# Attention with heads: seven PSUM banks for the scores, in places of three and four

## The diff under test

The scores get seven PSUM banks. A round (period) has seven units in two places, three banks and four banks; a batch's 48 units take seven rounds, the last of 3 + 3 units. ScalarE's activation covers three or four banks, 14 of them a batch. `probs` becomes a ring of three rounds of seven units. The number of mixing steps in a round follows from which exponentials of earlier rounds exist: 3, 3, 4, 4, 3, 3 in rounds two to seven and 4 in the first round of the next batch. There is no bank for `misc` alone: it is the seventh bank of the scores, which a batch's last round leaves free. The projection of batch b-1 is issued there, after the scores of batch b's last round; VectorE adds it at the start of its next pass, and the scores of the second place wait for that add.

```diff
-SPAN = 3
-ORDER_IN_SLOT = ((0, 0), (1, 0), (0, 1), (1, 1), (2, 0), (2, 1))
-SLOTS = UNITS // SPAN
-NP = 6
+PLACES = ((0, 3), (3, 4))
+RING = 7
+PERIODS = -(-UNITS // RING)
+SLOTS = PERIODS * len(PLACES)
+NP = 3
+ORDER_IN_SLOT = ((0, 0), (1, 0), (0, 1), (1, 1), (2, 0), (3, 0), (2, 1), (3, 1))
+
+def slot_units(s):
+    first, size = PLACES[s % len(PLACES)]
+    first += s // len(PLACES) * RING
+    return range(first, min(first + size, UNITS))
+
+def slot_of(u):
+    return next(s for s in range(SLOTS) if u in slot_units(s))
+
+def mixable(i):
+    return sum(slot_of(GROUPS * (x // PAIRS) + 2 + x % PAIRS) < i * len(PLACES) for x in range(PAIRS * KT))
...
-        probs = c.sb("probs", [128, NP, SPAN * GQ])
+        probs = c.sb("probs", [128, NP, RING * GQ])
...
-        score = c.ps("score", [128, 2 * SPAN * 512])
+        score = c.ps("score", [128, RING * 512])
         numer = c.ps("numer", [128, 512])
-        misc = c.ps("misc", [128, 512])
-        slot_ps = score[:, :].rearrange("p (s g c) -> p s g c", s=2, g=SPAN)
+        bank = score[:, :].rearrange("p (n c) -> p n c", n=RING)
+        misc = bank[:, RING - 1, :]
...
             def scores(b, s, shifted):
                 j, n = b % 2, b * SLOTS + s
-                if n >= 2:
-                    pe.wait_ge(exped, n - 1)
+                units = slot_units(s)
+                if n >= len(PLACES):
+                    pe.wait_ge(exped, n - len(PLACES) + 1)
+                if s == len(PLACES) - 1:
+                    if b >= 2:
+                        pe.wait_ge(added, b - 1)
+                    elif b == 0:
+                        pe.wait_ge(biased, 1)
...
+            def project(b):
+                pe.wait_ge(att_ready, b + 1)
+                if b:
+                    pe.wait_ge(added, b)
+                else:
+                    pe.wait_ge(wo_in, 16 * H)
+                for p in range(PAIRS):
+                    last = pe.matmul(misc[0:SQ, 256:256 + D], att[:, p, :], wo2[:, p, :],
+                                     start=(p == 0), stop=(p == PAIRS - 1))
+                last.then_inc(y_full, 1)
...
-                    for i in range(SLOTS // 2):
+                    for i in range(PERIODS):
                         if b < B:
-                            scores(b, 2 * i, shifted)
-                            scores(b, 2 * i + 1, shifted)
-                        if i == 3 and b:
...
-                            last.then_inc(y_full, 1)
+                            for n in range(len(PLACES)):
+                                scores(b, i * len(PLACES) + n, shifted)
+                        if i == PERIODS - 1 and 0 < b < B:
+                            project(b - 1)
                         if i == 0:
                             if b:
-                                for x in range(3 * (SLOTS // 2) - 4, PAIRS * KT):
+                                for x in range(mixable(PERIODS - 1), PAIRS * KT):
                                     mix(b - 1, x // PAIRS, x % PAIRS)
                         elif b < B:
-                            for x in range(max(3 * i - 4, 0), 3 * i - 1):
+                            for x in range(mixable(i - 1), mixable(i)):
                                 mix(b, x // PAIRS, x % PAIRS)
+                project(B - 1)
...
-                act.activation(probs[:, n % NP, :].rearrange("p (g q) -> p g q", g=SPAN), slot_ps[:, n % 2, :, 0:GQ],
+                act.activation(probs[:, period % NP, first * GQ:(first + size) * GQ].rearrange("p (g q) -> p g q", g=size),
+                               bank[:, first:first + size, 0:GQ],
                                ACT.Exp, scale=HSCALE).then_inc(exped, 1)
...
                 for b in range(B + 1):
+                    if b >= 2:
+                        add(b - 2)
...
                     if b:
-                        dve.wait_ge(y_full, b)
-                        dve.tensor_tensor(k.x[:, b - 1, :], k.x[:, b - 1, :], misc[0:SQ, 256:256 + D], ALU.add).then_inc(added, 1)
-                        dve.wait_ge(added, b)
-                        moments(k, fin, dve, (b - 1,))
+                        if b >= 2:
+                            dve.wait_ge(added, b - 1)
+                            moments(k, fin, dve, (b - 2,))
...
+                add(B - 1)
                 dve.wait_ge(added, B)
+                moments(k, fin, dve, (B - 1,))
```

## What the kernel has to compute

```python
def _L1_xattn_ref(q, k, v, wq, bq, wk, bk, wv, bv, wo, bo):
    qh, kh, vh = (proj(q, wq, bq), proj(k, wk, bk), proj(v, wv, bv))   # (B, 16, s, 8)
    scores = jnp.einsum('bhqd,bhkd->bhqk', qh, kh) / np.sqrt(DK)
    attn = jax.nn.softmax(scores, axis=-1)
    out = jnp.einsum('bhqk,bhkd->bhqd', attn, vh)
    out = out.transpose(0, 2, 1, 3).reshape(b, s, D)
    return out @ wo + bo
...
x = x + _L1_xattn_ref(_layernorm(x, axis=-1), ctx_1024, ctx_1024, ...)   # layer 2 adds a mask, layer 3 a norm of q and k
```

## Where the time went without the edit

| what | before |
|---|---|
| median of three runs | 2226.02 us |
| the profiled execution's own time | 2227.48 us |
| its span | 2225.7 us |
| TensorE matmuls busy | 1996.5 us (90%) |
| ScalarE busy | 1439.2 us (65%) |
| VectorE busy | 1276.6 us (57%) |
| TensorE / ScalarE busy from 820 to 1100 us (attention of layer 1) | 267.46 / 249.59 of 280 us |
| granted TensorE clock from 820 to 1100 us | 1.00 |

### Its profile

The page is one execution under the profiler, slowest core; times in us unless marked ns, Lnnn a source line. Parts: engine busy times, 40 slices in busy tenths (PEclk is TensorE's granted clock), DMA queues, the critical chain, the costliest instruction groups (busy, mean ns, idle before and its releaser), DMA issues. The chain is left out here.

```text
span 2225.7 us, 46867 instructions
## 1 busy us (share of the span) xinstructions
PE 1996.5 (90%) x19070; PEld 1337.1 (60%) x19070; DVE 1276.6 (57%) x1915; ACT 1439.2 (65%) x1817; POOL 229.1 (10%) x299
## 2 busy tenths in 40 slices
PE   4887998989989779999958999998978999998999
PEld 2554765946748456666646666665646666665554
DVE  5653343353443567777568888855457777754333
ACT  2334556366554578888848888885438888885331
POOL 1006033042340400000010000000010000000000
PEclk9998998989989889999978999998998999998999
DMA  6887547266364456555315555521024556522000
GB/s 182 258 258 249 193 154 277 86 222 236 135 240 166 161 205 209 199 201 186 112 66 191 198 188 208 204 77 50 1 84 163 197 190 209 201 79 77 4 4 8
DMA packets 116539, 352.01 MB, mean 158 GB/s; under 512 B 17057, under 2 KB 51743, under 8 KB 115839
## 3 DMA queue, kind: packets, MB, share of 16 engines
q1 hardware_dynamic: 102542, 321.35, 41.5%
q0 software_dynamic: 13776, 27.54, 4.2%
HBM read 257.58 MB, written 91.23 MB: 157 GB/s over the span
## 5 line engine op out<-in xcount | busy, mean ns | idle before, releaser
L1032 ACT ACTIVATE a_probs<-a_score 128x1200 f32<-128x1200 f32 x768 | 842.5, 1173 | 116.1 <-PE a_score L937 116.1
L937 PE MATMUL a_score<-a_qstack,a_kstack 64*128 64x200 f32 x4608 | 457.6, 298 | 55.0 <-ACT a_probs L1032 42.3
L937 PEld LDWEIGHTS a_score<-a_qstack,a_kstack 64*128 64x128 f32 x4608 | 364.5, 189 | 208.7 <-ACT a_probs L1032 118.9
L898 PE MATMUL a_numer<-a_probs,a_v 128*18 128x200 f32 (+1 forms) x9216 | 474.3, 337 | 1.7 <-DVEq L1155 0.7
L898 PEld LDWEIGHTS a_numer<-a_probs,a_v 128*18 128x18 f32 (+1 forms) x9216 | 229.4, 97 | 137.8 <-issue 17.7
L1094 DVE SCALAR_TENSOR_TENSOR a_kstack<-a_kstack,k_lows,a_kraw 128x2888 fp32r<-128x2888 f32 x96 | 309.5, 3224 | 4.0 <-ACT a_kstack L999 2.3
L1089 DVE CAST a_kstack<-a_kraw 128x2888 fp32r<-128x2888 f32 x90 | 149.5, 1661 | 24.7 <-DMA a_kraw<-keys 14.7
L2270 ACT ACTIVATE f_hidden<-f_ph,f_b 128x400 f32<-128x400 f32 x128 | 75.8, 594 | 89.3 <-PE f_ph L2190 82.0
L1935 ACT ACTIVATE f0r_hidden<-f0r_ph 128x512 f32<-128x512 f32 x112 | 66.9, 598 | 94.3 <-PE f0r_ph L1850 94.2
L1850 PEld LDWEIGHTS f0r_ph<-f0r_xsT,f0r_w 128*128 128x128 f32 x896 | 112.2, 192 | 18.9 <-DVE f0r_w L2001 4.1
L1850 PE MATMUL f0r_ph<-f0r_xsT,f0r_w 128*128 128x128 f32 x896 | 120.2, 277 | 3.3 <-DVE kv_made L694 1.6
(11 more groups left out here) (360 smaller groups left out, 2706.0 us busy)
## 6 DMA issues: line engine op xcount, KB each, us to landing
a_kraw<-keys SPq DMA_DIRECT2D x192, 722.0 KB, 5.7
values<-kv_vst SPq DMA_DIRECT2D x32, 1296.0 KB, 5.5
a_v<-values SPq DMA_DIRECT2D x48, 864.0 KB, 4.5
keys<-kv_made SPq DMA_DIRECT2D x48, 722.0 KB, 7.2
l0a_ctxT<-in_ctxT SPq DMA_DIRECT2D x16, 722.0 KB, 7.7
kv_ctxT<-in_ctxT SPq DMA_DIRECT2D x16, 722.0 KB, 6.3
l0a_ctx<-in_ctx SPq DMA_DIRECT2D x16, 704.0 KB
l0a_mask<-in_mask_BxSxS_ik SPq DMA_DIRECT2D x16, 564.1 KB
```

The source lines that it names most:

```text
L898: last = pe.matmul(numer[32 * g:32 * g + PC, p * 2 * SQ:(p + 1) * 2 * SQ], v[0:rows(t), j, t, (2 * g + p) * PC:(2 * g + p + 1) * PC], prob ...
L937: last = pe.matmul(slot_ps[:, n % 2, i, e * 2 * SQ:(e + 1) * 2 * SQ], kstack[half, j, g * SK + t * 128:g * SK + (t + 1) * 128], qstack[hal ...
L1032: act.activation(probs[:, n % NP, :].rearrange("p (g q) -> p g q", g=SPAN), slot_ps[:, n % 2, :, 0:GQ], ACT.Exp, scale=HSCALE).then_inc(ex ...
```

## Measured

Change in run time: -1.6%.

The changed kernel takes 2190.7 us, the median of four runs (2185.53 to 2195.23), against 2226.63 us for the kernel before; the ratio is 0.9841 with a 95% interval of 0.9815 to 0.9868. That is 35.9 us less. The three stretches of exponentials, from first to last start, are 12.7, 11.9 and 11.9 us shorter, 36.5 us together (944.4 to 907.9): the whole gain lies in them. These lengths are those of the two profiled executions, which took 2227.48 and 2195.23 us, at the same granted clock (0.949). What lies outside the stretches took 4.3 us longer in the second; ahead of them, the first exponential starts anywhere from 791.6 to 804.1 us in the traces of this case.

What follows compares the result with a forecast made beforehand. The handover between ScalarE and TensorE bounds the attention; 0.8 + 0.14, about 0.95 us a batch, saves 45 us for 48 batches, taken as 36 us because the projection gives some back: 2190 us, range 2168 to 2216.

Steps and rivals of the forecast that it cites:

- a flat discount, booked on the projection: Projection's four matmuls, moved to a round of only six units, give some back: 36 us taken instead of 45.
- The mechanism: Attention stretches: the handover between two almost equally loaded engines, ScalarE and TensorE, sets the time; the round deepens to 3 + 4.
- Pauses of ScalarE: ScalarE's idle time between exponentials: four of 0.41 us a batch (1.64 us) become 3.5 of 0.24 us (0.84 us).
- the row that the prediction took as agreement: Profile row of ScalarE's exponentials: 30.4 us idle for 14.3 batches, said to agree with 1.64 us a batch.
- the batch's ends: Where the prediction put the rest of the 30.4 us idle that four pauses a batch left uncovered.
- The prediction's own chain: TensorE between two exponentials: scores 0.69, three mixing steps 1.21, next scores about 0.69 us; 2.59 against ScalarE's 2.18 us left.
- ScalarE's own work: Exponentials of a batch: 8 x 1.09 + 6 x 1.43 = 17.3 us, against 17.4 before; 0.14 us saved.
- Eight scores in the time of six: TensorE's large-slot scores alternate between the array's halves without a lone pair, so they stay at 0.69 us.
- 45 us of gain: Attention, before the projection's discount: 0.8 + 0.14, about 0.95 us a batch, over 48 batches.
- The prediction's case for a slower kernel: Large slot's scores do not pair: 0.92 us, excess 0.47 us in five of seven rounds, 2255 us; chance of slower 0.10.

## Looking back

### Why the prediction was right, and which step was off

The time, 2190 us forecast and 2190.7 us measured, came out through a sum in which the gain from ScalarE's pauses was taken too large and a flat discount, booked on the projection, made up for it. The mechanism held; that the time agrees to 1 us is luck.

**What bounds the kernel.** The prediction said that the handover between ScalarE's exponentials and TensorE's order (scores, mixing, next scores) sets the time, and that a deeper round pays for it less often. That the deeper round is the main cause is shown: with everything of the change except its depth (rounds of 3 + 3 units, the same even mixing as before) the kernel took 2224.2 us, a ratio to the kernel before of 1.0006 (0.9984 to 1.0029); with 3 + 4 it took 2190.7 us. In the traces a batch takes 19.66 us before, 19.58 with the change but not its depth, and 18.96 with it, so a small part of the gain (0.08 of 0.70 us) comes with the rest of the change. A batch has seven rounds of scores and mixing instead of eight, and TensorE's waits for the exponentials fall from 42.3 to 21.9 us. The gain can be read on either engine, since busy and idle time fill the same stretches: on ScalarE 5.8 us of work and 27.8 us of idle time, on TensorE 14.6 us of busy time (931.9 to 917.3 us for the same count of matmuls) and 20.0 us of idle time (56.7 to 36.7 us). TensorE's split between busy and idle is not firm: with one mixing step moved to the next round, its scores were 9.9 us less busy (452.6 to 442.7) and 7.4 us more idle (36.7 to 44.1), and the kernel's time was the same. One thing stays open: a large place's eight scores take no longer than a small one's six, no run made them longer, and so it is not shown how much of the deeper round's gain rests on that.

**Pauses of ScalarE (the term that was mis-sized).** Forecast: four of 0.41 us of idle time a batch, 1.64 us, falling to 3.5 of 0.24 us, 0.84 us, a gain of 0.80. In the same measure, the idle times in brackets, a batch had five before, 0.35 to 0.50 us each, 2.11 us in all, and has after it 0.23, 1.02 and three of about 0.10 us, 1.54 us: a gain of 0.57. (By the starts of the activations it is 2.66 and 2.09 us; these pauses are 0.11 us longer, as an activation's record ends 0.11 us after the next could have begun.) The count before could be read from the row that the prediction took as agreement: 30.4 us in 280 us is 2.13 us a batch of 19.66 us, and what four pauses did not cover was put down to the batch's ends. After, the round with the projection is what the forecast lacked. From the scores that wait for ScalarE (935.28) to the next exponential (938.38) TensorE needs 0.62 us for scores, 0.61 for the projection, 1.14 for the mixing and 0.73 until the next scores are there, 3.10 us; ScalarE, until 937.35, has 2.07 us of work left; the difference, 1.03 us, is the 1.02 us in brackets there. The prediction's own chain, 2.59 us against 2.18 us of work, is made of record lengths that overlap: from start to start it is 2.49 against 2.07 us, with the same excess.

**ScalarE's own work.** Forecast 17.4 to 17.3 us a batch, a gain of 0.14. Start to start, an activation of 1200 elements takes 1.065 us and one of 1600 takes 1.39 us: 16 x 1.065 = 17.04 against 8 x 1.065 + 6 x 1.39 = 16.86 us, a gain of 0.18. The size was about right, and it is small: with the large activation cut in two, 20 a batch instead of 14, the kernel still took 2200.7 us. The Trainium skill's page "ScalarE: Activation LUTs", section "What ACT_TABLE_LOAD costs", gives 186 ns + 0.833 ns an element for an activation with immediate scale and bias, and about 93 ns of overlap between two; the traces agree within 20 ns (1173 and 1502 ns for 1200 and 1600 elements, 0.11 us of overlap).

**Eight scores in the time of six.** Right: 0.62 us for both, from the start to the next work. The reason given, that they alternate between the array's halves, is only partly right: with another order, in which a half comes twice in a row, the eight took 0.63 us and the kernel 2191.3 us. The scores of three units put four matmuls on one half and two on the other, those of four units four on each, and the times fit the half with four setting the pace (a pair every 0.11 us after the second); how TensorE pairs them in the other order stays open. The Trainium skill's page "TensorE: Matmul & The Clock Gate", section "Part 3: Packing small matmuls — row/col tiling", says that matmuls in different row groups run at once, and the trace agrees (the two starts of a pair of the eight lie 0 to 11 ns apart); it also says that matmuls are never reordered, while here the eight started in four pairs in the records even in the order that put a half twice in a row, and the measurement decides.

**The projection.** The prediction took 45 us of gain and 9 us off for the projection's move. In rounds of 3 + 3 units the move costs nothing that can be measured: with it, and evenly mixed, the kernel took 2224.2 us, the time of the kernel before. The pause of 1.13 us after a batch's last exponential, which looks like its price, is TensorE's order seen from ScalarE: the projection stood in that order before too, where its round paused ScalarE for 0.50 us in brackets (931.95). A mixing step taken out of that round made the pause 0.79 us and the next one 0.34 us longer, and the time stayed at 2190.75 us; the projection made twice added 0.44 us to a batch in the trace, the 0.43 us that its second four matmuls take, and the kernel took 2206.7 us. So the discount was right in amount and wrong in cause: it stood for pauses counted too favourably.

**The way to the other side.** The prediction's case for a slower kernel rested on scores of the large slot that do not pair and take 0.92 us. They took 0.62 us, so it did not come to pass.

### What to carry to other kernels

Where two engines hand work to and fro in rounds and both are nearly full, fewer and larger rounds pay for the handover less often. Read what a change brings from the time of a whole batch, start to start; a pause of one engine may only move (1.13 us became 0.79, and the next grew by 0.34), and idle time in brackets leaves out pauses under the end of a record. Spread the work between the handovers evenly: 2 and 4 mixing steps instead of 3 and 3 cost 42 us, more than the deeper round brought. Price a move by a run that makes the move alone; a long wait next to the moved work is no measure of its cost.

### What the runs showed of the hardware

Two score matmuls more cost nothing (0.62 us for six and for eight) where the fuller half of the array already had four. The same four projection matmuls took 0.61 us alone and 0.43 us behind four others. An activation more, where it splits one of 1600 elements into two of 800, cost about 0.035 us in the measured time; by the starts, two of 800 take 2 x 0.72 us where one of 1600 takes 1.39, 0.05 us more.
